# Matmuls that nobody reads, ahead of and inside the routing of two expert layers

## What was changed

Each routing gets a PSUM tile of its own, psW, and a helper that issues bf16 matmuls of 512 columns into it: the identity as weights, a tile of ones read four times over as the moving operand. Fourteen are issued after the wait for the router weights and ahead of the first transpose, and one in each of the 16 turns of the block loop, behind the wait for the copied block and ahead of the scoring matmuls. No instruction reads psW.

```diff
+        psW = m.psum("psW", [P, 4, P])
...
             pe.wait_ge(router_loaded, 32 if cfg.biased else 16)
...
+            def stay_awake(times):
+                for _ in range(times):
+                    nc.tensor.matmul(psW[:], keep.ident_bf[:], keep.ones_bf[:].unsqueeze(1).broadcast_to([P, 4, P]),
+                                     start=True, stop=True)
+
+            stay_awake(14)
             transpose(0)
             for b in range(NB):
                 if b + 1 < NB:
                     transpose(b + 1)
                 pe.wait_ge(xT_ready, b + 1)
+                stay_awake(1)
                 for k in range(KT):
                     last = nc.tensor.matmul(psL[:, b, :], xT[:, b % 2, k, :], router[:, k, :], start=(k == 0), stop=(k == KT - 1))
                 last.then_inc(scored, 1)
```

## The program it belongs to

```python
x = x + tanh(g_xattn[0]) * L0_xattn(layernorm(x), ctx, ...)
x = x + tanh(g_ffn[0])   * L0_ffn(layernorm(x), ...)      # top 2 of 16 experts
x = x + tanh(g_xattn[1]) * L1_xattn(layernorm(x), ctx, ...)
x = x + tanh(g_ffn[1])   * L1_ffn(layernorm(x), ...)      # top 4 of 16 experts

# inside L1_ffn (L0_ffn has the same shape, with a softmax over all scores)
logits = x @ router_weight.T + router_bias
top_val, top_idx = top_k(logits, TOP_K)
```

## Baseline

| what | value |
|---|---|
| median of three runs | 1131.38 us (1130.9 to 1132.33) |
| profiled execution: its own time, and its span | 1128.2 us, 1126.5 us |
| mean granted TensorE clock over the span | 0.846 |
| TensorE busy, share of the span | 71% |
| VectorE busy, share of the span | 69% |
| last work of the attention before, first routing | 304.68 us |
| granted clock between 306.0 and 307.0 us | 0.50 |
| last normed block, first routing | 318.3 us |
| load of the router weights, issue to landing, median of two | 1.9 us |
| first transpose and arrival of the logits, second routing | 769.47 and 788.96 us |

### Its profile

The page is one execution under the profiler, slowest core; times in us unless marked ns, Lnnn a source line. Parts: engine busy times, 40 slices in busy tenths (PEclk is TensorE's granted clock), DMA queues, the critical chain, the costliest instruction groups (busy, mean ns, idle before and its releaser), DMA issues. The chain is left out here.

```text
span 1126.5 us, 22030 instructions
## 1 busy us (share of the span) xinstructions
PE 801.7 (71%) x6146; PEld 541.8 (48%) x6147; DVE 779.0 (69%) x2011; ACT 559.5 (50%) x1472; POOL 509.1 (45%) x590
## 2 busy tenths in 40 slices
PE   2588888888772866601668888857239999999930
PEld 1223333332271655400335555536128999999930
DVE  7888878886357222228768888834987888888748
ACT  2046666667522433314268888842125566565612
POOL 5624434440013777733314445312144666667634
PEclk9569999999955999955779999965559999999975
DMA  7846665662061333341000000003912222222339
GB/s 236 182 100 125 135 133 125 127 132 40 2 229 32 95 102 102 103 144 62 7 15 15 22 14 14 0 1 118 431 73 68 89 91 90 88 84 93 84 105 305
DMA packets 107017, 113.06 MB, mean 100 GB/s; under 512 B 10705, under 2 KB 97633, under 8 KB 106209
## 3 DMA queue, kind: packets, MB, share of 16 engines
q1 hardware_dynamic: 91056, 76.46, 24.6%
q0 software_dynamic: 12288, 33.57, 9.8%
q10 hardware_dynamic: 3616, 2.36, 0.9%
HBM read 76.12 MB, written 36.24 MB: 100 GB/s over the span
## 5 line engine op out<-in xcount | busy, mean ns | idle before, releaser
L547 DVE TENSOR_REDUCE a_nm<-a_psA 128x2 f32<-128x512 f32 x256 | 167.9, 687 | 39.8 <-PE a_psA L645 37.1
L491 ACT ACTIVATE a_E<-a_psB 128x512 f32<-128x512 f32 x256 | 145.9, 597 | 89.4 <-PE a_psB L680 66.2
L1868 PE MATMUL L_t_psG<-L_t_xT,L_t_wtile 128*128 128x128 f32 x1280 | 159.2, 278 | 2.0 <-ACT L_t_xT L1696 1.9
L1868 PEld LDWEIGHTS L_t_psG<-L_t_xT,L_t_wtile 128*128 128x128 f32 x1280 | 153.6, 193 | 14.0 <-issue 9.9
L1666 POOL DMA_INDIRECT L_results<-L_t_y,L_target x128 | 127.5, 996 | 72.0 <-DVE L_t_y L1823 53.2
L1660 POOL DMA_INDIRECT L_t_x<-L_normed,L_source x128 | 124.4, 972 | 58.5 <-PE L_t_psX L1856 31.1
L680 PE MATMUL a_psB<-a_qstk,a_kstk 60*128 60x256 bf16 x512 | 97.2, 282 | 29.9 <-DMA a_kstk<-a_stack 11.3
L899 POOL TENSOR_TENSOR a_kexp<-a_kT,a_headmask 128x1024 f32<-128x1024 f32 x32 | 60.0, 1897 | 110.6 <-DVE a_kT L1073 84.9
L645 PE MATMUL a_psA<-a_kstk,a_qstk 60*128 60x256 bf16 x512 | 105.3, 300 | 5.9 <-DVE a_nm L547 3.3
L965 ACT ACTIVATE a_E<-a_S,a_nmax 128x128 f32<-128x128 f32 x256 | 98.8, 389 | 2.4 <-DVE a_rden L1102 2.4
L1723 ACT ACTIVATE L_t_wtile<-L_wup 128x1024 f32 x80 | 83.5, 1046 | 23.0 <-issue 13.9
(11 more groups left out here) (243 smaller groups left out, 1693.8 us busy)
## 6 DMA issues: line engine op xcount, KB each, us to landing
L_c_rows<-L_results SPq DMA_DIRECT2D x24, 512.0 KB, 4.7
a_stack<-a_hi SPq DMA_DIRECT2D x32, 192.0 KB, 2.4
a_qstk<-a_stack SPq DMA_DIRECT2D x32, 192.0 KB
a_kstk<-a_stack SPq DMA_DIRECT2D x32, 192.0 KB
a_stack<-a_mid SPq DMA_DIRECT2D x32, 128.0 KB, 2.1
L_normed<-L_r_xn SPq DMA_DIRECT2D x2, 2048.0 KB, 8.3
L_wdown<-in_L_down SPq DMA_DIRECT2D x1, 4096.0 KB, 35.0
L_wup<-in_L_up SPq DMA_DIRECT2D x1, 3072.0 KB, 15.9
```

What stands on the lines that cost most here:

```text
L491: nc.scalar.activation(E[:, c % 8], psB[c % 2][:], ACT.Exp, scale=SCALE0).then_inc(b_exp, 1)
L547: nc.vector.tensor_reduce(nm[:, v, tt, 4 * k + e:4 * k + e + 3:2], psA[c % 2][:], AX.X, ALU.max, negate=True).then_inc(a_max, 1)
L1868: last = nc.tensor.matmul(psG[b.u][:, f * P:f * P + P], wtile[:, b.u % 2, k, f * P:f * P + P], xT[:, b.u % 2, k, :], start=(k == 0), stop= ...
```

## Forecast, written ahead of the run

TensorE at half clock was taken to bound both routings; raising its clock, net of the added matmuls, would save about 3.3 us and 2.5 us, 5.8 us in all, giving a forecast of 1125.8 us, range 1119 to 1136.

## On the chip

The edit hardly moved the run time (-0.37%).

| what | before | after |
|---|---|---|
| median, twelve runs each | 1130.28 us (1128.74 to 1132.33) | 1125.93 us (1123.16 to 1130.41) |
| ratio, 95% interval | | 0.9963 [0.9954, 0.9972] |
| profiled execution: span | 1126.5 us | 1124.0 us |
| mean granted TensorE clock over the span | 0.846 | 0.866 |

The change makes the kernel faster by 4.35 us in the medians (1130.28 less 1125.93), 0.4%; 1125.8 us had been forecast.

A forecast was written before the change was run, and what follows sets the result against it.

The forecast's parts named there:

- TensorE bounds the stage, at half clock: Both routings: TensorE sets the end at granted clock 0.50; VectorE idles 10.64 us before the first routing's last logits.
- A block at full clock costs half of 1.22 us, plus 0.2 us for the single matmul, 0.8 us in all and 13 us for sixteen: Routing block loop: if the clock stays up, sixteen blocks take 13 us, logits at about 325.8 instead of 329.1.
- The fourteen delay the transposes by 2.7 us in the first routing, and by some 0.8 us more in the second: Before the loop: fourteen start about 307.2, clock rises after some 3 us, end near 312.3; later in the second routing.
- Savings of 3.3 and 2.5 us, 5.8 us in all: First and second routing: logits earlier by about 3.3 and 2.5 us; what follows them only moves earlier.
- The way to slower, that the clock falls back between the single matmuls: Routing loops: fourteen delay the start 3.7 us, blocks take about 1.6 us, 1150 us in all; chance of slower 0.25.
- The theory put to the test then: Block loop without single matmuls: clock falls back to 0.50, later blocks 1.17 us, time within 3 us of kernel before.
- The other way to slower, that the clock does not rise: Both routings: blocks of about 1.6 us, some 9 us lost in each, 1150 us in all; chance of slower 0.25.

## Afterwards

### Why the prediction was right, and where a step of it was off

The main cause: fourteen wide matmuls in a row bring TensorE's granted clock from 0.50 (1.2 GHz) to 1.00 (2.4 GHz) just ahead of a loop of 16 blocks that TensorE bounds, and the clock stays up through it. That took the kernel from 1130.28 us to 1125.93 us. In a second set of runs on one chip, with the fourteen alone the kernel took 1119.92 us against 1129.67 us without the change; with the single matmuls alone, where the clock stayed at 0.50, it took 1143.77 us.

- **TensorE bounds the stage, at half clock.** Right. VectorE's wait for the last logits was 10.64 us in each routing and became 7.09 and 9.05 us. What follows the logits only moved earlier: from the logits to the first gather of the first layer it is 31 us in both profiles.
- **A block at full clock costs half of 1.22 us, plus 0.2 us for the single matmul, 0.8 us in all and 13 us for sixteen.** Both parts were mis-sized, in opposite directions. From the first transpose to the logits the change took 13.92 us, 0.87 us a block. With the single matmuls taken out it was 11.75 and 11.62 us, 0.73 us a block and not 0.61: the half left out ScalarE's copy of 0.38 us, which does not get faster with TensorE's clock and then sets the start of the scoring matmuls. The single matmul cost about 0.14 us a block and not 0.2. It seems to fill part of that wait: in the change the copy has ended at 322.42, 0.25 us before the single matmul behind it starts. At half clock, where the copy holds nothing up, a single matmul cost its full 0.43 us.
- **The fourteen delay the transposes by 2.7 us in the first routing, and by some 0.8 us more in the second.** Counted from the start of the layer norm, the first transpose came 2.0 us later in the first routing and 4.0 us later in the second, where the fourteen stand behind the load of the router bias as well and start 3.33 us after the layer norm does (1.61 us in the first). The clock rose 3.6 and 4.1 us after the first of the fourteen, where 3 us had been taken; over the eight routings profiled with the fourteen in front it rose after 2.7 to 4.2 us.
- **Savings of 3.3 and 2.5 us, 5.8 us in all.** By their stages the routings gained 3.55 and 1.58 us, 5.1 us in sum, and the timed medians 4.35 us. That this is so near is partly luck. By the prediction's own terms (3 us at 0.44 us a matmul, the rest at 0.22) the fourteen end at 311.8 and not at 312.3, and 13 us after 312.3 is 325.3 and not 325.8. Without these two slips it would have forecast some 4.3 us for the first routing; the slips happened to offset a block that was priced too low. The forecast time of 1125.8 us also started from a median of 1131.38 us, where the kernel before came out at 1130.28 us over twelve runs; the gain forecast was 5.6 us.
- **The way to slower, that the clock falls back between the single matmuls.** It did not happen, and this was not because of the single matmuls. The prediction had read from the kernel before that TensorE's own stream of narrow matmuls and weight loads does not raise the clock, which is true, and left open what the single matmuls do for it. The theory put to the test then, that they are what holds the clock up, was wrong: with them taken out the granted clock was still 1.00 to the end of the loop, and the kernel was 5.4 us faster than with them.
- **The other way to slower, that the clock does not rise.** The run without the fourteen is this case in part: each turn took 1.60 us, as forecast for it (about 1.6), and the kernel lost 14.1 us.

So the change gains less than the clock gives: its 32 single matmuls cost 4.5 us over both routings, and the wait that the fourteen stand behind costs at least as much (5.1 us by the stages). Put ahead of the wait for the router weights, which they do not read, they made the kernel 7.1 us faster than the change as it is, 1118.21 us against 1125.27 us. Whether fewer than fourteen would do, and what it is about them that raises the clock, was not tried.

### What to carry to other kernels

A stage bound by a fully busy TensorE may still run at a granted clock of 0.50, so read the clock before calling it bound; wide matmuls that nobody reads can then pay in front of it, where the engine idles anyway, and they belong ahead of any wait that they do not need. They should end close to the loop, though: after the last matmul of the loop the granted clock was back at 0.50 after 0.3 us in one routing (the fourteen alone, the first) and after 2.2 us in another (the change, the second). Test the part that raises the clock and the part that is meant to hold it apart from each other; here the first gave all the gain and the second only cost. The price of such a matmul depends on the clock that it meets: 0.43 us for 512 columns at 0.50, 0.15 us visible at 1.00 in a loop that would otherwise wait for another engine. A loop that ran at half clock also need not halve: here ScalarE's copy became the next limit, at 0.68 us a turn where half would have been 0.585 us.

### What the runs showed of the hardware

The same loop of work runs steadily at either level of the clock. Entered at 0.50 in the kernel before, it stayed at 0.50 for its 19.5 us, in which TensorE was busy for 19.4 us; entered at 1.00, behind the fourteen alone, it stayed at 1.00 for its 11.75 us (313.14 to the logits at 324.89). With one matmul of 512 columns in each turn of 1.60 us and none in front, the clock stayed at 0.50 for the 25 us that they ran. The fourteen are not the only work that raises it: in the kernel before, float32 matmuls of 128 columns that ran from 842.41 had it up by about 845.2. The Trainium skill's page "TensorE: Matmul & The Clock Gate", in its section "What's actually happening", says that the throttled state is the default and that activity releases it; the rise behind the fourteen agrees. The loop that was entered at 0.50 does not: TensorE was busy for all of 4.00 us in the window from 320 to 324, and the clock did not rise there or later in the loop. Here the measurement decides.
